# First batch's scores made ahead of most folded values, and six row moves of the distances issued from GpSimd's queue

**Trace summary.** One profiled execution on the slowest core, in us unless ns is written; L12 is line 12 of the kernel. 1 busy time (PEld: TensorE's weight loads), 2 busy tenths in 40 slices (PEclk: granted clock), 3 DMA queues, 4 the chain that ended last, 5 costly groups with the idle time before them and its releaser, 6 DMA issues.

```text
span 557.2 us, 8664 instructions
## 1 busy us (share of the span) xinstructions
PE 481.3 (86%) x2703; PEld 379.0 (68%) x2703; DVE 430.8 (77%) x1120; ACT 351.0 (63%) x628; POOL 81.8 (15%) x145
## 2 busy tenths in 40 slices
PE   4888699999987999988838108999999999999996
PEld 3656687888756888846814008767888888888884
DVE  3665998883998899986589987587987776777676
ACT  1568635655464756534377101298999999999994
POOL 8048833505170000000000000000000000000000
PEclk9799999999999999999759658999999999999998
DMA  8500000009002144300100000003100111111002
GB/s 252 119 2 1 0 1 0 0 12 290 1 2 81 33 124 123 114 2 3 35 13 2 0 1 0 2 1 110 52 0 20 58 38 58 38 56 38 1 1 75
DMA packets 18819, 24.48 MB, mean 44 GB/s; under 512 B 6507, under 2 KB 9375, under 8 KB 18527
## 3 DMA queue, kind: packets, MB, share of 16 engines
q1 hardware_dynamic: 17327, 21.09, 12.5%
q10 hardware_dynamic: 1456, 2.95, 1.6%
HBM read 21.93 MB, written 1.44 MB: 42 GB/s over the span
## 4 chain that ended last, share of the span: by engine, by line
PE 67%; DVE 22%; ACT 4%; issue 3%; ACTq 2%; DMA 2%; DVEq 0%
PE PS L1736 15%; PE PS L1740 14%; PE PS L1737 14%; PE PS L1773 6%; PE PS L1644 5%; PE PS L1762 3%; PE PS L1699 2%; DVE R L1164 2%; ACTq L1561 2%; DVE R L1044 2%; DMA cn<-in_ctx 1%; DVE A L870 1%; DVE R L1162 1%; DVE glu_lo L887 1%; DVE R L1041 1%
## 5 line engine op out<-in xcount | busy, mean ns | idle before, releaser
L1221 DVE TENSOR_TENSOR gelu_lo<-R,gelu_hi 128x512 fp32r<-128x512 f32 x128 | 88.6, 692 | 42.0 <-ACT gelu_hi L1599 38.1
L1593 ACT ACTIVATE R<-PS,b1c 128x512 f32<-128x512 f32 x128 | 88.0, 688 | 7.6 <-PE PS L1740 3.0
L1599 ACT ACTIVATE gelu_hi<-R 128x512 fp32r<-128x512 f32 x128 | 81.0, 633 | 4.1
L1644 PE MATMUL PS<-ident 128*128 128x128 f32 x288 | 36.8, 291 | 28.6 <-DVE R L1164 27.0
L1644 PEld LDWEIGHTS PS<-ident 128*128 128x128 f32 x288 | 36.0, 206 | 30.1 <-DVE R L1164 27.7
L1736 PE MATMUL PS<-gelu_hi,fc_lo 128*128 128x512 f32 x128 | 51.2, 400 | 0.8 <-DVE gelu_lo L1221 0.8
L1740 PE MATMUL PS<-x_hi,fc_hi 128*128 128x512 f32 (+1 forms) x128 | 50.6, 396 | 0.4 <-DVE T L1238 0.4
L1736 PE MATMUL PS<-x_hi,fc_lo 128*128 128x512 f32 (+1 forms) x128 | 51.0, 398 | 0.0
L1737 PE MATMUL PS<-x_lo,fc_hi 128*128 128x512 f32 (+1 forms) x128 | 50.8, 397 | 0.0
L1737 PE MATMUL PS<-gelu_lo,fc_hi 128*128 128x512 f32 x128 | 49.9, 390 | 0.0
L1740 PE MATMUL PS<-gelu_hi,fc_hi 128*128 128x512 f32 x128 | 49.9, 390 | 0.0
(11 more groups left out here) (383 smaller groups left out, 1097.5 us busy)
## 6 DMA issues: line engine op xcount, KB each, us to landing
Y<-comb_rows SPq DMA_DIRECT2D x48, 128.0 KB, 2.9
we<-comb_rows SPq DMA_DIRECT2D x18, 256.0 KB, 3.1
R<-in_L_ffn_fc_w SPq DMA_DIRECT2D x1, 2048.0 KB, 9.2
we<-in_L_ffn_We SPq DMA_DIRECT2D x3, 512.0 KB, 7.8
sel_words<-comb_rows SPq DMA_DIRECT2D x6, 256.0 KB, 3.3
X<-in_x ACTq DMA_DIRECT2D x1, 1024.0 KB, 5.7
R<-in_L_xattn_Wkv ACTq DMA_DIRECT2D x1, 1024.0 KB, 8.3
out<-X SPq DMA_DIRECT2D x4, 256.0 KB, 2.5
```

The lines of the kernel that those rows point to most:

```text
L1221: v.tensor_tensor(gelu_lo[:, u % 4, :], gelu[:, u % 4, :], gelu_hi[:, u % 4, :].bitcast(F32), ALU.subtract).then_inc(gelu_lo_done, 1)
L1593: s.activation(gelu[:, u % 4, :], bank(u % 4), ACT.Gelu_apprx_tanh, bias=b1c[:, u:u + 1]).then_inc(gelu1, 1)
L1599: s.activation(gelu_hi[:, u % 4, :], gelu[:, u % 4, :], ACT.Copy).then_inc(gelu_hi_done, 1)
L1644: pe.matmul(bank(k, P), ident[:, :], ident[:, :], start=True, stop=True)
```

**Timings so far.**

- time, median of 3 runs: 561.48 us (559.09 to 563.73)
- profiled execution: 558.91 us, of which the span is 557.2 us
- TensorE busy (PE): 481.3 us, 86% of the span
- VectorE busy (DVE): 430.8 us, 77%
- ScalarE busy (ACT): 351.0 us, 63%
- GpSimd busy (POOL): 81.8 us, 15%
- granted TensorE clock, mean: 0.945 of full speed

**Computes.**

```python
lat = layernorm(latents, ln_l_w, ln_l_b)
ctx = layernorm(context, ln_c_w, ln_c_b)
q = (lat @ Wq)...;  k, v = split(ctx @ Wkv)
attn = softmax(clip(einsum('bhnd,bhsd->bhns', q, k) * scale, -11, 11))
out  = einsum('bhns,bhsd->bhnd', attn, v).reshape(b, n, INNER) @ Wo + bo
...
D = pairwise_euclidean(small, large)            # 77 x 512 for each batch
# R[i, j] = D[i, j] + min(R[i-1, j], R[i, j-1], R[i-1, j-1]), row after row
```

**Modification.** TensorE makes the `A` items, then only the first 10 of the 16 `BT` items, then the scores of strips 0 and 1, then the other 6 `BT` items, the scores of strip 2, and the `I_B` items (the transposes of `BT`). The `BT` and `I_B` items use banks 0, 1, 6 and 7 in place of 2 to 5. The scores of the first strips wait for the low half of batch 0 alone; GpSimd makes the low halves of batches 2 and 3 after its copies for the next strips. ScalarE loads its tables and takes the hyperbolic tangent before the `A` items, and takes the copies of the last 6 `BT` items and of 8 of the 12 `I_B` items, VectorE those of 4. `BT` moves to the words of `PT`. Of the 16 chunks of the distances' rows, chunks 4, 8 and 12 (both transfers) are issued from GpSimd's queue, and 13 are left on each of the other two.

```diff
-BY_ACT = [n < I_A or n % 2 == 0 for n in range(N_PREP)]
+
+
+def by_act(n):
+
+    if n < I_A:
+        return True
+    if n < I_BT:
+        return n % 2 == 0
+    if n < I_B:
+        return n >= I_BT + BT_AHEAD or n % 2 == 0
+    return n >= I_B + 4
+
+
+BT_AHEAD = 10
+BY_ACT = [by_act(n) for n in range(N_PREP)]
+
+
+def prep_bank(n):
+    return 2 + n % 4 if n < I_BT else (0, 1, 6, 7)[(n - I_BT) % 4]
...
+        BT = R4[:, 0:B * HS].rearrange("p (b n) -> p b n", b=B)
...
+        BY_POOL = [4, 8, 12]
...
-            for b in range(B):
+            for b in range(2):
                 A_low(b)
             for j in range(3):
                 lat_step(4 + j, 1, j)
+            for b in range(2, B):
+                A_low(b)
...
+            g.wait_ge(dtw_init, 1)
+            g.wait_ge(cost_sqrt, len(COST_BANKS))
+            for c in BY_POOL:
+                for up in (True, False):
+                    g.dma_start(*skewed(c, up)).then_inc(skew[c], 16)
...
+            prepared(I_A, I_B)
...
-            for n in range(3):
-                softmax(n, n)
+            softmax(0, 0)
+            prepared(I_B, N_PREP)
+            softmax(1, 1)
+            softmax(2, 2)
...
+            prepared(0, I_K + 1)
+            ln_root(LN_LAT)
+            prepared(I_K + 1, I_K + 6)
+            s.wait_ge(prep_act, I_CT + 1)
+            s.activation(csq[:, :, :], cT[:, :, :], ACT.Square, scale=0.5).then_inc(misc_act, 1)
+            prepared(I_K + 6, I_A)
+            s.wait_ge(in_small, 16 * N_SMALL)
+            s.activation(tg[:, :], gains[:, :], ACT.Tanh).then_inc(misc_act, 1)
+            bring(ACT.Exp)
+            prepared(I_A, I_BT)
+            s.wait_ge(prep_act, emptied(I_BT - 1)[0])
+            s.wait_ge(prep_dve, emptied(I_BT - 1)[1])
+            A_high(0)
+            prepared(I_BT, I_BT + BT_AHEAD)
+            A_high(1)
             exps(0, 0)
             exps(1, 1)
+            prepared(I_BT + BT_AHEAD, I_B)
+            exps(2, 2)
+            A_high(2)
+            prepared(I_B, N_PREP - 4)
+            A_high(3)
+            prepared(N_PREP - 4, N_PREP)
...
-                s.dma_start(*skewed(c, False)).then_inc(skew[c], 16)
+                if c not in BY_POOL:
+                    s.dma_start(*skewed(c, False)).then_inc(skew[c], 16)
...
+                    if j == 1 and not last:
+                        pe.wait_ge(A_lo_done, B)
...
+            def values_out(h):
+                k = item(I_BT + h)
+                r = slice(DH * (h % 2), DH * (h % 2) + DH)
+                pe.matmul(bank(k, B * S), wo[r, h // 2, :], vT[r, h // 2, :], start=True, stop=True).then_inc(prep_done, 1)
+
+            pe.wait_ge(in_wo, 16)
             pe.wait_ge(t_evac, 4 * T_LAT + 4)
-            pe.wait_ge(A_lo_done, B)
-            for n in range(3):
-                scores(n, 0, n)
+            for h in range(BT_AHEAD):
+                values_out(h)
+            have(I_BT - 1)
+            pe.wait_ge(A_lo_done, 1)
+            scores(0, 0, 0)
+            scores(1, 0, 1)
+            for h in range(BT_AHEAD, H):
+                values_out(h)
+            scores(2, 0, 2)
+            have(I_B - 1)
```

More of the change, by code:

```diff
@@ L124, in build @@
         R3 = sb("R3", [P, B * HS])
-        BT = R3[:, :].rearrange("p (b n) -> p b n", b=B)
-        Et = BT
+        Et = R3[:, :].rearrange("p (b n) -> p b n", b=B)
         Bc = sb("Bc", [P, B, len(KC), D])
@@ L436, in prep_out @@
         def prep_out(n, copy):
-            k = 2 + n % 4
+            k = prep_bank(n)
             if n == I_COLS:
@@ L512, in _ @@
             for c in range(G16):
-                sp.dma_start(*skewed(c, True)).then_inc(skew[c], 16)
+                if c not in BY_POOL:
+                    sp.dma_start(*skewed(c, True)).then_inc(skew[c], 16)
             sp.wait_ge(comb_out, B)
@@ L797, in _, with prepared @@
                                 col("ln_l_w"), col("ln_l_b"), ALU.mult, ALU.add).then_inc(t_evac, 1)
[L798 to L801, removed]
+            def prepared(lo, hi):
+                for n in range(lo, hi):
+                    if not BY_ACT[n]:
+                        v.wait_ge(prep_done, n + 1)
+                        prep_out(n, lambda o, i: v.tensor_copy(o, i)).then_inc(prep_dve, 1)
+            prepared(I_A, I_B)
             v.wait_ge(misc_act, 2)
@@ L1380, in _ @@
             s.activation(ln_c[:, :], bank(6, 2), ACT.Copy).then_inc(ln_c_out, 1)
[L1381 to L1404, removed]
@@ L1405, in _, with prepared @@
-            s.wait_ge(in_small, 16 * N_SMALL)
-            s.activation(tg[:, :], gains[:, :], ACT.Tanh).then_inc(misc_act, 1)
-            bring(ACT.Exp)
+            def prepared(lo, hi):
+                for n in range(lo, hi):
+                    if BY_ACT[n]:
+                        s.wait_ge(prep_done, n + 1)
+                        if n == I_CT:
+                            s.activation(cT[:, :, :], bank(2 + n % 4, B * S).rearrange("p (b s) -> p b s", b=B), ACT.Copy,
+                                         scale=-2.0).then_inc(prep_act, 1)
+                        elif n == I_CLT:
+                            s.wait_ge(ln_c_out, 1)
+                            s.activation(clT, bank(2 + n % 4, B * S), ACT.Identity, bias=ln_c[:, 1:2],
+                                         scale=ln_c[:, 0:1]).then_inc(prep_act, 1)
+                        else:
+                            prep_out(n, lambda o, i: s.activation(o, i, ACT.Copy)).then_inc(prep_act, 1)
@@ L1410, in exps, with A_high @@
+            def A_high(b):
+                s.activation(A_hi[:, b, :], A[:, b, :], ACT.Copy).then_inc(A_hi_done, 1)
             def exps(n, jj):
@@ L1430, in weights_out @@
                         s.activation(PT[0:KC[9], 9, P * j:P * j + P], src[0:KC[9], 1, :], ACT.Copy).then_inc(pt_free, 1)
+            prepared(0, I_K + 1)
[13 more added lines that the diff above has]
+            A_high(1)
             exps(0, 0)
             exps(1, 1)
+            prepared(I_BT + BT_AHEAD, I_B)
[4 more added lines that the diff above has]
+            prepared(N_PREP - 4, N_PREP)
             def attention(b, last):
                 for j in range(4):
-                    if not (last and j > 1):
-                        exps(4 * b + j + 2, j + 2)
                     weights_out(4 * b + j, b, j)
+                    if not (last and j > 0):
+                        exps(4 * b + j + 3, j + 3)
             with s.Fori(0, B - 1) as b:
@@ L1672, in item @@
                     pe.wait_ge(prep_act if BY_ACT[n - 4] else prep_dve, q[0] if BY_ACT[n - 4] else q[1])
-                return 2 + n % 4
+                return prep_bank(n)
             def have(n):
@@ L1710, in _ @@
             t_set(T_LAT, Y, normed(LN_LAT))
[L1711 to L1731, removed]
             def split_product(dst, w_hi, w_lo, x_hi, x_lo, start=True, stop=True, before_last=None):
@@ L1786, in attention @@
                 weighted_values(b, 3, 4).then_inc(pv_done, 1)
-            pe.wait_ge(t_evac, 4 * T_LAT + 4)
-            pe.wait_ge(A_lo_done, B)
-            for n in range(3):
-                scores(n, 0, n)
+            have(I_COLS)
+            for h in range(H):
+                k = item(I_A + h)
+                r = slice(DH * (h % 2), DH * (h % 2) + DH)
+                pe.matmul(bank(k, B * S), wqT[r, P * (h // 2):P * (h // 2) + P], kT[r, h // 2, :],
+                          start=True, stop=True).then_inc(prep_done, 1)
+            def values_out(h):
+                k = item(I_BT + h)
+                r = slice(DH * (h % 2), DH * (h % 2) + DH)
+                pe.matmul(bank(k, B * S), wo[r, h // 2, :], vT[r, h // 2, :], start=True, stop=True).then_inc(prep_done, 1)
+            pe.wait_ge(in_wo, 16)
+            pe.wait_ge(t_evac, 4 * T_LAT + 4)
+            for h in range(BT_AHEAD):
[8 more added lines that the diff above has]
+            have(I_B - 1)
+            pe.wait_ge(const0, 10)
+            for b in range(B):
+                for g, ks in enumerate(B_GROUPS):
+                    k = item(I_B + 3 * b + g)
+                    for q in ks:
+                        ins = pe.transpose(bank(k, P, KC[q], P * (q % 4)), BT[:, b, P * q:P * q + KC[q]], ident[:, :])
+                    ins.then_inc(prep_done, 1)
+            have(N_PREP - 1)
             with pe.Fori(0, B - 1) as b:
```

**Forecast.** It took a serial chain through GpSimd's low halves and VectorE's softmax as the bound before, ScalarE as the limit after. Attention 4.9 us plus moves 0.6 gave 5.5 us gained: 556.0 us, range 552.5 to 559.5.

**After the run.** The edit hardly moved the run time (-0.44%).

| | before | after |
|---|---|---|
| median of 17 runs each | 559.16 us | 557.98 us |
| lowest to highest | 558.70 to 563.97 | 555.76 to 558.69 |
| profiled execution, and its span | 558.91, 557.2 us | 558.15, 556.4 us |
| TensorE (PE) busy | 481.3 us | 484.8 us |
| VectorE (DVE) busy | 430.8 us | 432.2 us |

The ratio of the runs is 0.9956, with a 95% interval from 0.9938 to 0.9974, so 1.5 to 3.5 us are gone by it. The medians lie only 1.2 us apart, because five of the 17 runs before took 560.5 to 564.0 us and none after took over 558.7 (in all sets of runs on record 19 of 51 before, and none of the 52 of the changed kernel and of the kernels of the experiments); no such long run was profiled, so why they are missing after the change stays open. Of the 17 runs after, four took 555.8 to 556.4 us and thirteen 557.8 to 558.7; the profiled one is of the thirteen.

The account below looks back on a forecast made before the run.

Parts of the forecast that it names:

- The wait for four low halves: First attention strips: GpSimd's four low halves (11.08 us) hold TensorE's first score product; one (2.8 us) releases it at about 41.
- The softmax of strips 0 to 2 runs beside this and should be ready: First attention strips: VectorE's softmax runs beside ScalarE's and TensorE's work and is ready in time; no time was counted for it.
- The start of TensorE's loop: Attention, before transposes and scores of two strips: ScalarE's 17.8 us from 37 us end at 54.8, about 55.5 with waits.
- The moves: Second layer's chunk transfers: three issues fewer on each queue shorten the recursion by 0.5 to 1 us, counted as 0.6.
- the forecast's slow case: Recursion: GpSimd's issues cost about 3 us each, chunk 12 lands near 290 us, not 279; about 567 us in all.
- 4.9 us forecast for the attention: Attention: transposes of strip 2, from which TensorE runs back to back, come at about 61.3 us in place of 66.2.

**Why the prediction had the direction and its size was too large.**

**The time: in the range, with luck.** The forecast was 556.0 us, 5.5 below 561.48, with a range from 552.5 to 559.5, and 557.98 lies in it. But 561.48 was the median of three runs (559.09, 561.48 and 563.73), and the median of 17 is 559.16. A range laid in the same way around 559.16 would end at 557.2 and miss. What the change gave was 1.2 us by the medians and 2.5 by the ratio of all runs, under half of the 5.5. That the kernel would stay within 1% had been given a chance of 0.49, and so it came.

**The wait for four low halves: the time right, the cause only a part.** The forecast said that the scores were held by four serial low halves on GpSimd and that one of them would be enough, which would bring the first score product from 50.8 to about 41 us. It came at 41.9, and VectorE's softmax, which stood last ahead of TensorE, starts 8.8 us earlier (44.37 in place of 53.21). That is where the gain comes from. But before the change TensorE stood idle for the low halves for 1.19 us only, behind 40 transposes that ended at 49.58, and ScalarE was busy with copies, a table load and the tangent until 51.67, just ahead of its first exponential (51.73). So one low half in place of four could by itself have brought that exponential hardly forward at all (an argument from the trace, not run). It came at 42.89 because the scores were also put ahead of these transposes and of the last six values, and the table load ahead of the folding. With all 16 folded values put ahead of the scores again, and the rest as changed, the ratio to the kernel before was 0.9955 in place of 0.9956; one trace of each would take 1.2 us back. Neither a kernel with the wait for all four put back alone nor one with the transposes put back ahead of the scores was run, so how the gain divides among these parts stays open.

**"The softmax of strips 0 to 2 runs beside this and should be ready": wrong, and the largest miss.** The forecast took the clamp, sum and multiplication of these strips to run unhindered beside the other engines. The last was ready 1.6 us too late. Two of GpSimd's low halves, which had run before while VectorE copied from PSUM, now run while VectorE clamps and multiplies in SBUF, and the two engines held each other up: one clamp took 2.47 us, the next 1.85, one multiplication 2.44, where 0.79 and 1.44 are the free lengths. With these two low halves left out, and nothing of ScalarE's or TensorE's work, the clamps were back at 0.79 and 0.80, TensorE's transposes of strip 2 went from 64.26 to 62.70 us, and the kernel took 555.61 us in place of 557.98. That is the largest single reason why the change gave so much less than the 5.5 us. The trace before held the warning: the clamp at 61.20 us, which came behind GpSimd's casts, took 1.64, and the one at 53.21, which came ahead of GpSimd's instruction, took 0.80, while that instruction took 0.97 in place of 0.46.

The Trainium skill, "SBUF — State Buffer", section "Who interferes with whom", says that VectorE and GpSimd share one pair of SBUF ports by an exclusive lock, which a VectorE instruction with one input takes in the modes that use both port pairs, a sum never, and one with two inputs in SBUF against a GpSimd instruction that reads SBUF: "Issue order, not op shape, decides who blocks." The trace agrees with that rule: the clamp ended 0.66 us after the low half that had begun before it, the copy of Bs took 2.47 us behind the multiplication, and the sum kept its 1.44 us beside a low half.

**The start of TensorE's loop: 1.4 us too early.** The forecast summed ScalarE's work from 37 us (17.8 us) and allowed 0.7 us of waits, for 55.5. The loop started at 56.9. ScalarE's work came to about 17.2 us, but it began at 37.58 and its last copy ended at 56.57, 19.0 us later: 1.8 us were waits, in steps of 0.2 to 0.6 us, for products of TensorE, some of which had themselves waited for a free bank. Another 0.35 us passed from its last copy to TensorE. Leaving out two of ScalarE's high halves (2.46 us) on top of the two low halves brought only 0.9 us at the first product with Bs, because ScalarE then waited 1.5 us for TensorE's transposes. It was a ring of three engines through four banks, and a sum over the busiest of them is its lower bound.

**The moves: 0.6 us forecast, 0.07 found.** The forecast had three issues fewer on each of two queues shorten the recursion, and took idle time in front of the recursion's rows as time that could be won. But a row that waits for a chunk takes 0.71 us even when nothing is late, where a later row takes 0.61, and before the change an issue took 0.73. So most rows could gain only some hundredths. Row 1 waited 0.72 us for its chunk where it had waited 0.57, and the 0.27 us that row 2 had waited came back as 0.28 ahead of row 3. From the last square root to the first comparison behind the recursion it was 33.23 us in place of 33.29, and to the warm-up transposes 66.82 in place of 66.89. GpSimd's queue did issue in time (0.56 us each, not the 3 us of the forecast's slow case, and 2.2 us to landing). With the moves back on two queues the kernel took 557.64 us against 557.98.

The Trainium skill, "DMA: Bandwidth & Descriptors", section "Issuing engines are not separate DMA queues", says that issuing from several engines saves only the issue time. The trace agrees: three issues fewer on each queue ended them 3.8 us earlier than 281.1 (277.3), 2.1 of it beyond the earlier start, and the stretch with the rows got 0.06 us shorter.

**What was not in the sum: the warm-up.** In the profiled execution half of the gain went in the 48 warm-up transposes, 8.07 us in place of 7.12, because TensorE's granted clock went from 1.2 to 2.4 GHz at the same time of the span although the transposes began 1.77 us earlier. In the four kernels of the experiments they took 7.2, 7.2, 7.0 and 8.4 us, with the attention changed in all four, so it varies and nothing ties it to the change. The stretch ahead of the folding varies as well: ScalarE's last copies of `A` begin at 34.96 to 36.55 us in the six traces. Whether one of the two parts the four runs at 556 us from the thirteen at 558 was not tried.

The sum of the profiled execution closes: 4.9 us forecast for the attention, less 1.4 (loop) and 1.6 (softmax), are 1.9, and the first product with Bs came 1.94 us earlier; plus 0.07 (moves), less 0.95 (warm-up) and some 0.2 between 67 and 268 us, are about 0.8, which is the difference of the spans.

**What to carry to other kernels.**

When a change moves work of VectorE forward in time, look at what GpSimd does in its new place: lengths taken from a trace hold only for the company the instruction had there, and a clamp of 0.8 us can become one of 2.5. For a chain through several engines and a ring of buffers, the work of the busiest engine is the lower bound, and its waits for the others belong on top (here 1.8 us on 17.2). Before naming one wait as the limit, look when the engines behind it would have been free without it: here TensorE 1.2 us earlier, and ScalarE no earlier. And a base of three runs can be off by more than the range allows for (561.48 against 559.16). Idle time in front of an instruction is worth what the step as a whole can lose, so compare the step's length with that of an equal step that waits for nothing.

**What the runs showed of the hardware.**

A row of the recursion with one more wait to pass takes 0.71 us in place of 0.61 even when the transfer landed long before: row 12 started 0.71 us behind row 11 (279.00 to 279.71), although its chunk had been issued by 271.8 us and such transfers landed within 2.4, and later rows stand 0.61 to 0.62 apart (283.06 to 283.68). A transfer of 17 to 22 KB that GpSimd issues cost its queue 0.56 us, less than the 0.73 of SyncE's and ScalarE's queues, and landed after 2.0 to 2.4 us.
